# Three graph layers on one core: chunks of two tiles in place of four

## The chip, the cores and the metric

The kernel runs on one core of a Trainium2 chip. The metric is the device time of one execution in microseconds (us); less is better. The core has a matrix engine (TensorE, PE in the profile), two engines for elementwise work (VectorE, DVE, and ScalarE, ACT), GpSimd (POOL), which here issues the gathers and scatters by index, and SyncE (SP), which issues the plain transfers. Each engine works off its own list of instructions in order and waits on semaphores for the others. Operands lie in the on-chip memory SBUF; matmul results lie in PSUM, in eight banks of 512 columns.

## The reference

A graph of N = 3125 nodes with D = 128 features and 53125 arcs, sorted by destination, goes through three layers. In a layer every arc carries a message, every node takes sum, sum of squares, maximum and minimum of the messages that arrive, and a dense part with two normalisations follows:

```
msg = concatenate([h[src], h[dst]]) @ Mw.T + Mb
s1, s2, mx, mn = segment sums of msg and msg*msg, max, min, by dst
var = relu(s2/deg - (s1/deg)**2); std = sqrt(var + 1e-30)
agg = concatenate([mx, mn, std, var])
u = concatenate([h, agg, agg*(logd/4), agg*(4/logd)]) @ Uw.T + Ub
u = batch norm of u / sqrt(N), over the nodes
h = leaky_relu(u @ mix_w.T + mix_b, 0.01) + h
h = elu(layer norm of h)
```

After the third layer, out = layer norm of (x + h), by rows.

## The kernel before

The nodes are ranked by degree and lie in T = 25 tiles of 128 rows. The product p = h @ Mw[:, :D].T (with its bias) is kept in a table in HBM together with its square, one row per node, so that a layer's messages are rows gathered from the table. The first layer reads a table by node number (`p0_table`, p_by_node in the profile), the later ones a table by rank (`p_table`, p_by_rank).

**Set-up.** Degrees are counted, nodes ranked, windows of arc sources gathered and shifted (VectorE, GpSimd). Beside that, TensorE transposes x and multiplies it by the first weights, chunk by chunk (L743 to L763); ScalarE copies the transposed chunk (L951) and writes product and square (L957, L958); SP stores each chunk into `p0_table` (L489 to L492). GpSimd scatters the rows by rank (L631), SP loads them back (L496 to L500), and the first gather (L687) starts when these indices have landed and all chunks of `p0_table` are stored (L691, L692). Then x by rank is transposed and multiplied, again by chunks, for the bases of layer 0 (`project(-1, c)`, L784 to L793, L965 to L970, L1312).

**stage_a, one per layer.** GpSimd issues 387 indirect gathers in 113 groups of up to four, into a ring of R = 14 buffers in `G`; it may fill a buffer again when VectorE has compared the group that was in it (L683). ScalarE first makes the bases, by chunks (`bases`, L975 to L984: `LOW`, and a scaled sum for each tile), then begins each tile (`begin`, L1005 to L1007). VectorE folds the groups into sum, maximum and minimum (`accumulate`, L1335 to L1337), adds the node's own row (`own_rows`) and closes the tile. TensorE turns the aggregates and multiplies them by the update weights (`turn`, `update`).

**stage_b, one per layer: the dense stage.** It starts when the batch statistics of all nodes are known and runs over the chunks as a pipeline written out by hand; in step s every engine works on several chunks at once, c = s, s-1, s-2, s-3:

- TensorE: `mix` (L891, chunk s), `variances` (L898, s-1), `centre_rows` (L904, L906, s), then `project` (L778, s-2) or, in the last layer, `add_input` (L916, L919, s-2).
- ScalarE: `exponential` (L1087, s-2), `add_bias` (L1068, s), `project` (L963, s-3), `inverse_deviation` (L1080, L1082, s-1), `square_centred` (L1075, s). In the last layer `final_deviation` (L1092, L1094) stands in place of L963, and `final_norm` (L1101, one instruction per tile) follows L1082.
- VectorE: `project` (L1308, s-3) or `final_statistics` (L1572, L1575, one each per tile), `elu_plus_one` (L1565, s-2), `leak` (L1551, s), `norm` (L1556, L1559, s-1).

The chunk buffers have two places (c % 2): `cb`, `o_sb`, and two PSUM banks for each of the products that overlap. A chunk of four tiles is 512 columns, a whole bank. In layers 0 and 1 SP stores each finished chunk of p and its square into `p_table` (L558 to L562), and the first gather of the next layer waits for all these stores (L695). In layer 2 GpSimd scatters each finished tile to the output (L699), and `final_norm` waits for the scatters of the chunk two before (L1099).

The list of chunks is made in one line, and everything above that says "by chunks" runs over it:

```
    CH = [(c, min(4, T - c)) for c in range(0, T, 4)]     # L177
    NC = len(CH)
```

With four tiles a chunk there are seven, six of four tiles and one of one.

Of the kernel before, what the change touches and what calls it, by code (L numbers as in the profile page):

```python
# [72 lines left out]
def build(nc, x, src, dst, w_p, b_p, w_q, w_h, w_u, w_mix, v_cols, out):  # L73
    N, D = x.shape
    L = w_mix.shape[0]
    E = src.shape[0]
    T = -(-N // P)
# [31 lines left out]
    for t, slots in SHARED.items():  # L109
        for s, ranges in enumerate(slots):  # L110
            for lo, hi, q in ranges:
                while lo < hi:
                    c, o = divmod(filled, P)
# [60 lines left out]
    early_groups = [n for n, g in enumerate(GROUPS) if g[1] < 0]  # L174
    END = {tile_groups[t][-1]: t for t in range(T)}
    CLOSE = {tile_groups[t][-1]: t for t in range(T - 1)}
    CH = [(c, min(4, T - c)) for c in range(0, T, 4)]  # L177
    NC = len(CH)
    chunk_of = [c for c, (_, nt) in enumerate(CH) for _ in range(nt)]
    INV_N = 1.0 / N  # L180
    BN_EPS, LN_EPS, STD_EPS, SLOPE, DELTA = 1e-5, 1e-5, 1e-30, 0.01, 4.0

    ctx = ExitStack()
    with ctx:
# [3 lines left out]
        def sem(name):  # L188
            return ctx.enter_context(nc.semaphore(name))
# [96 lines left out]
        o_sb = carve(2 * 4 * D).rearrange("p (b f) -> p b f", b=2)  # L286
# [96 lines left out]
        base_ready = Signal(sem("bases_ready"), NC)  # L383
# [67 lines left out]
        f_out = [sem(f"outputs_scattered{i}") for i in range(2)]  # L451

        def rows_out(c):

            return 16 * sum(CH[i][1] for i in range(c % 2, c + 1, 2))

        block = ctx.enter_context(nc.Block())

        def hot(t):
            return slice(t * P, (t + 1) * P)  # L460

        def cols(c):
            t0, nt = CH[c]
            return slice(t0 * P, (t0 + nt) * P)
# [6 lines left out]
        def _(sp):  # L471
# [16 lines left out]
            sp.wait_ge(s_info, 1)  # L488
            for c, (t0, nt) in enumerate(CH):  # L489
                sp.wait_ge(s_p0, c + 1)  # L490
# [26 lines left out]
            for t, _, lo, hi, q, c, o in PARTS:  # L517
                sp.dma_start(shared_index[o:o + hi - lo, c, :], by_rank[t * P + lo:t * P + hi, q:q + 2])\
                    .then_inc(s_sidx, 16)
# [5 lines left out]
            def shared_rows(l):  # L525

                sp.wait_ge(shared_in.sem, shared_in.at(l, 16 * NOV))
                if l == 0:
                    sp.wait_ge(s_firstp, 16 * len(SHARED))
                else:  # L530
                    sp.wait_ge(p_stored.sem, p_stored.at(l - 1, 16 * NC))
                for n, (t, _, _, _) in enumerate(GROUPS):
                    if not shared_slots[n]:
                        continue
                    if n >= R:
                        sp.wait_ge(dve_used.sem, dve_used.at(l, n - R + 1))
                        if l == 0:
                            sp.wait_ge(rank_kept.sem, rank_kept.at(l, kept_to[n - R]))
                    for i, s in enumerate(shared_slots[n]):
                        at = own_slots[n] + i  # L540
                        for lo, hi in OWN[t, s]:
                            sp.dma_start(G[lo:hi, n % R, at, 0:2 * D], p_table[t * P + lo:t * P + hi, :])\
                                .then_inc(brought[n].sem, 16)
                        for _, _, lo, hi, _, c, o in (p for p in PARTS if p[:2] == (t, s)):
                            sp.dma_start(G[lo:hi, n % R, at, 0:2 * D], shared[o:o + hi - lo, c, 0:2 * D])\
                                .then_inc(brought[n].sem, 16)

            for l in range(L - 1):
# [8 lines left out]

                for c, (t0, nt) in enumerate(CH):  # L558
                    sp.wait_ge(p_copied.sem, p_copied.at(l, c + 1))
# [10 lines left out]
        def _(pool):  # L570
# [48 lines left out]
            for b, (t0, t1) in enumerate(BATCHES):  # L619
                for t in range(t0, t1):  # L620
                    g.indirect_dma_start(win_i[:, t, :], None, windows,  # L621
                                         bass.IndirectOffsetOnAxis(ap=row_i[:, t:t + 1], axis=0),
                                         bounds_check=NW - 1, oob_is_err=False).then_inc(s_wing[b], 16)
# [3 lines left out]
            for b, (t0, t1) in enumerate(BATCHES):  # L627
                pool.wait_ge(s_ready, b + 1)
                pool.sem_inc(s_turn, 1)
                for t in range(t0, t1):  # L630
                    g.indirect_dma_start(rank_dram, bass.IndirectOffsetOnAxis(ap=rank_i[:, t:t + 1], axis=0),  # L631
                                         rows[:, t, :], None, bounds_check=NP - 1,
                                         oob_is_err=False).then_inc(s_rowd, 16)
# [29 lines left out]
            def gather(l):  # L663

                for n, (t, _, k0, _) in enumerate(GROUPS):
                    table, w = (p_table, 2 * D) if l else (p0_table, W)
                    if n == tile_groups[2][0]:
                        if l == 0:
                            pool.wait_ge(s_sidx, 16 * len(PARTS))
                        if l == 1:  # L670
                            pool.wait_ge(s_skept, 1)
                        for c in range(NOV):
                            g.indirect_dma_start(shared[:, c, 0:w], None, table,
                                                 bass.IndirectOffsetOnAxis(ap=shared_index[:, c, 0:1], axis=0))\
                                .then_inc(shared_in.sem, 16)
                    if n == R:
                        if l == 0:
                            pool.wait_ge(s_extra, 1)
                            pool.sem_inc(s_turn, 1)
                        extras(l)  # L680
                    if n >= R:

                        pool.wait_ge(dve_used.sem, dve_used.at(l, n - R + 1))  # L683
                        if l == 0:
                            pool.wait_ge(rank_kept.sem, rank_kept.at(l, kept_to[n - R]))
                    for j in range(own_slots[n]):
                        g.indirect_dma_start(G[:, n % R, j, 0:w], None, table,  # L687
                                             bass.IndirectOffsetOnAxis(ap=index[:, t, k0 + j:k0 + j + 1], axis=0))\
                            .then_inc(gathered[n % R].sem, 16)
# [3 lines left out]
            for l in range(L):  # L693
                if l:
                    pool.wait_ge(p_stored.sem, p_stored.at(l - 1, 16 * NC))  # L695
                gather(l)
            for t in range(T):
                pool.wait_ge(f_done, t + 1)
                g.indirect_dma_start(out, bass.IndirectOffsetOnAxis(ap=index[:, t, NODE:NODE + 1], axis=0),  # L699
                                     o_sb[:, (t // 4) % 2, (t % 4) * D:(t % 4 + 1) * D], None,  # L700
                                     bounds_check=N - 1, oob_is_err=False).then_inc(f_out[(t // 4) % 2], 16)
            for c in (NC - 2, NC - 1):
                pool.wait_ge(f_out[c % 2], rows_out(c))

# [2 lines left out]
        def _(pe):  # L707
# [35 lines left out]
            for s in range(NC + 1):  # L743
# [7 lines left out]
                c = s - 1  # L751
# [101 lines left out]
            def update(l, t):  # L853
                z = ps[:, 4, 0:3 * D]
                if t == 0:
                    pe.wait_ge(w_ready.sem, w_ready.at(l, 1))
                if t % 4 == 0:
                    pe.wait_ge(base_ready.sem, base_ready.at(l, t // 4 + 1))
                if t >= 1:
                    pe.wait_ge(u_ready.sem, u_ready.at(l, t))  # L860
                mm(z, hT[:, hot(t)], w_own[:, :], start=True, stop=False)  # L861
                pe.wait_ge(agg_copied.sem, agg_copied.at(l, t + 1))
                for i in range(4):
                    ins = mm(z, aggT[:, t % 2, i * D:(i + 1) * D], w_u_sb[:, i, :], start=False, stop=i == 3)  # L864
                ins.then_inc(z_done.sem, 1)
# [7 lines left out]
            def stage_a(l):  # L873
                own_weights(l)
                for t in range(T):
                    if t == 0 and l < L - 1:
                        weight_sums(l)
                    if t == T - 1:
                        update_last(l)
                    else:  # L880
                        turn(l, t)
                        update(l, t)
                    turn_update(l, t)
                    if t == 1:
                        lend(l)
# [248 lines left out]
        def _(dve):  # L1134
# [239 lines left out]

            def own_rows(l, n):
                t = GROUPS[n][0]
                if t % 4 == 0:
                    dve.wait_ge(base_ready.sem, base_ready.at(l, t // 4 + 1))
                dve.wait_ge(dve_used.sem, dve_used.at(l, n + 1))
                ch.step(TT(run[:, 0, :], run[:, 0, :], base[:, t, S1:S2 + 1, :].rearrange("p a d -> p (a d)"), ALU.add))  # L1380
                if t:
                    ch.step(TT(top[:, 0, :], top[:, 0, :], base[:, t, TOP, :], ALU.max))
                    ch.step(TT(low[:, 0, :], low[:, 0, :], base[:, t, LOW, :], ALU.min))
                ch.wait()
# [245 lines left out]
```

## Time and profile before

| | |
|---|---|
| median of 3 runs | 1804.22 us (1802.66 to 1804.8) |
| the profiled execution's own time | 1803.16 us |
| its span in the profile | 1801.4 us |
| POOL busy in the span | 1220.6 us (68%) |
| DVE busy | 1099.0 us (61%) |
| PE busy | 674.4 us (37%) |
| ACT busy | 464.6 us (26%) |
| first gathers of layers 0 and 1 | at 130.50 and 679.75 us of the span |

The profile gives one execution. Times are counted from the span's start. The timeline shows each instruction's start and duration, its engine and line, what it writes and reads, and in brackets how long its engine had been idle and what ended that. A line with several instructions in a row is merged (x4). The busy time of POOL in L687 is that of issuing a gather, not of the transfer.

### The profile page before, as it was taken

The page shows a single profiled execution, that of the slowest core. Times are in us where ns is not written, and L with a number is a line of the kernel's source. Part 1 is how long each engine was busy: PE and PEld are TensorE (multiplying, and loading weights), DVE is VectorE, ACT ScalarE, POOL GpSimd, SP SyncE. Part 2 cuts the span into 40 slices and gives each one's busy share as a digit, 9 for nine tenths or more (in the row PEclk, how much of TensorE's full clock was granted, in tenths as well). Part 3 has the DMA queues.
Part 4 walks back from the last instruction along what each step waited for, and adds up shares of the span by engine and source line. Part 5 has one row for each costly group of instructions (what it writes and reads, how often), then busy time and mean ns, then how long its engine had stood idle before and what let it go on. Part 6 is the DMA issues. An engine that isn't in the chain of part 4 may idle for free. (4 is left out here: it accounts for less than half of the span.)

```text
span 1801.4 us, 10333 instructions
## 1 busy us (share of the span) xinstructions
PE 674.4 (37%) x2106; PEld 388.1 (22%) x2106; DVE 1099.0 (61%) x2142; ACT 464.6 (26%) x1025; POOL 1220.6 (68%) x1356
## 2 busy tenths in 40 slices
PE   5534543433221272343333222273433342222164
PEld 5413221221110141221211111131221121111022
DVE  8833767666556653667766555654576666555654
ACT  0116222222211156222211111147222221111135
POOL 3567777777777706777777777705777777777725
PEclk9996776666656695766656666676666666666678
DMA  7156444334444324443333333314444333333311
GB/s 73 35 145 174 117 120 114 106 108 108 109 111 105 103 78 117 118 120 114 105 108 108 108 108 108 105 61 122 121 119 116 105 108 108 108 108 107 105 39 36
DMA packets 98721, 188.61 MB, mean 105 GB/s; under 512 B 34326, under 2 KB 58598, under 8 KB 98654
## 3 DMA queue, kind: packets, MB, share of 16 engines
q0 software_dynamic: 59968, 160.68, 31.8%
q1 hardware_dynamic: 38691, 27.30, 6.3%
q14 instruction: 47, 0.39, 0.1%
q8 instruction: 15, 0.25, 0.1%
HBM read 169.15 MB, written 16.29 MB: 103 GB/s over the span
## 5 line engine op out<-in xcount | busy, mean ns | idle before, releaser
L687 POOL DMA_INDIRECT G<-p_by_rank,index x774 | 733.0, 947 | 340.6 <-issue 232.2
L1335 DVE TENSOR_TENSOR ps<-ps,G 128x1024 f32<-128x1024 f32 (+3 forms) x237 | 264.9, 1118 | 478.8 <-ACT ps L1007 292.9
L687 POOL DMA_INDIRECT G<-p_by_node,index x387 | 366.9, 948 | 124.6 <-issue 114.0
L849 PE MATMUL ps<-wide_ident,agg 128*128 128x128 f32 x288 | 80.3, 434 | 849.8 <-ACT agg L1020 849.8
L864 PE MATMUL ps<-w_u_sb,aggT 128*128 128x384 f32 x576 | 280.1, 646 | 0.0
L849 PEld LDWEIGHTS ps<-wide_ident,agg 128*128 128x128 f32 x288 | 51.5, 217 | 865.1 <-ACT agg L1020 865.1
L864 PEld LDWEIGHTS ps<-w_u_sb,aggT 128*128 128x128 f32 x576 | 157.0, 273 | 146.5 <-issue 75.2
L1013 ACT ACTIVATE msq<-tot,rdeg 128x128 f32<-128x128 f32 x75 | 30.1, 401 | 553.3 <-DVE tot L1471 537.0
L1337 DVE TENSOR_TENSOR ps<-ps,G 128x512 f32<-128x512 f32 (+3 forms) x237 | 150.1, 633 | 0.0
L1336 DVE TENSOR_TENSOR ps<-ps,G 128x512 f32<-128x512 f32 (+3 forms) x237 | 150.0, 633 | 0.0
L861 PE MATMUL ps<-w_own,hT 128*128 128x384 f32 x144 | 107.1, 847 | 0.0
L1471 DVE TENSOR_REDUCE tot<-ps 128x256 f32<-128x1024 f32 x72 | 88.2, 1225 | 2.5
L1005 ACT ACTIVATE ps<-G 128x1024 f32<-128x1024 f32 x72 | 73.5, 1021 | 7.0 <-DMA G<-p_by_rank,index 7.0
L871 PE MATMUL ps<-wide_ident,u_sb 128*128 128x128 f32 x75 | 25.4, 338 | 127.3 <-DVE u_sb L1503 127.3
L1501 DVE SCALAR_TENSOR_TENSOR u_sb<-ps,amp,u_sb 128x128 f32<-128x128 f32 x75 | 26.3, 351 | 75.6 <-ACT u_sb L1039 73.7
L1039 ACT ACTIVATE u_sb<-ps 128x128 f32<-128x128 f32 x75 | 20.7, 276 | 196.6 <-PE ps L864 185.8
L1033 ACT ACTIVATE aggT<-ps 128x512 f32<-128x512 f32 x72 | 43.0, 597 | 91.0 <-PE ps L849 91.0
L621 POOL DMA_INDIRECT base<-windows,row_i x25 | 26.8, 1072 | 48.1 <-DVE row_i L1183 40.8
L1045 ACT ACTIVATE uT<-ps,v_sb 128x128 f32<-128x128 f32 x75 | 27.4, 365 | 108.6 <-PE ps L871 108.6
L1020 ACT ACTIVATE agg<-agg,eps_std 128x128 f32<-128x128 f32 x75 | 30.1, 401 | 96.6 <-DVE agg L1496 96.6
L699 POOL DMA_INDIRECT out_h<-G,index x25 | 25.1, 1003 | 41.1 <-ACT G L1101 35.3
L1475 DVE TENSOR_REDUCE agg<-ps 128x128 f32<-128x512 f32 x72 | 49.0, 680 | 0.0
(240 smaller groups left out, 1253.5 us busy)
## 6 DMA issues: line engine op xcount, KB each, us to landing
G<-p_by_rank,index POOLq DMA_INDIRECT x774, 2.8
G<-p_by_node,index POOLq DMA_INDIRECT x387, 2.8
p_by_rank<-base SPq DMA_DIRECT2D x12, 512.0 KB, 2.9
p_by_node<-G SPq DMA_DIRECT2D x6, 514.0 KB, 3.7
w_u_sb<-in_w_u SPq DMA_DIRECT2D x3, 768.0 KB
x_r<-rows_by_rank SPq DMA_DIRECT2D x1, 1600.0 KB, 8.4
p_by_rank<-base SPq DMA_DIRECT2D x12, 128.0 KB, 3.3
windows<-src_pad SPq DMA_DIRECT2D x1, 1118.0 KB, 22.8
```

The lines of the kernel that those rows point to most:

```text
L687: g.indirect_dma_start(G[:, n % R, j, 0:w], None, table, bass.IndirectOffsetOnAxis(ap=index[:, t, k0 + j:k0 + j + 1], axis=0))\
L849: ins = nc.tensor.transpose(ps[:, 2, i * D:(i + 1) * D], agg[:, t % 2, i * D:(i + 1) * D], ident[:, :])
L861: mm(z, hT[:, hot(t)], w_own[:, :], start=True, stop=False)
L864: ins = mm(z, aggT[:, t % 2, i * D:(i + 1) * D], w_u_sb[:, i, :], start=False, stop=i == 3)
L1005: f(run, G[:, n % R, :, 0:2 * D], ACT.Copy)
L1013: f(msq[:, t % 2, :], tot[:, t % 2, 0:D], ACT.Square, scale=rdeg[:, t:t + 1]).then_inc(mean_sq.sem, 1)
L1033: f(aggT[:, t % 2, :], ps[:, 2, :], ACT.Copy).then_inc(agg_copied.sem, 1)
L1335: TT(run[:, 0:nk, :], run[:, 0:nk, :], G[:, n % R, 0:nk, 0:2 * D], ALU.add)
L1336: TT(top[:, 0:nk, :], top[:, 0:nk, :], here, ALU.max)
L1337: TT(low[:, 0:nk, :], low[:, 0:nk, :], here, ALU.min).then_inc(dve_used.sem, 2 if j == 1 else 1)
L1471: sums = v.tensor_reduce(tot[:, t % 2, :], run.rearrange("p k f -> p f k"), AX.X, ALU.add)
L1475: least = v.tensor_reduce(agg[:, t % 2, D:2 * D], low.rearrange("p k d -> p d k"), AX.X, ALU.min)
```

## The change

Chunks hold two tiles in place of four: twelve chunks of two tiles and one of one. The last chunk is one tile in both. Four places that had the four written out now ask the list. All work by chunks changes with it: each such instruction handles 256 columns in place of 512, there are 13 of each in place of 7, and each chunk's semaphore steps and stores become 13 too. Instructions that go by tiles stay as they are. The output buffer `o_sb` and the chunk buffers `cb` keep two places, each now half filled.

```diff
-    CH = [(c, min(4, T - c)) for c in range(0, T, 4)]
+    CH = [(c, min(2, T - c)) for c in range(0, T, 2)]
...
             for t in range(T):
+                c = chunk_of[t]
                 pool.wait_ge(f_done, t + 1)
                 g.indirect_dma_start(out, bass.IndirectOffsetOnAxis(ap=index[:, t, NODE:NODE + 1], axis=0),
-                                     o_sb[:, (t // 4) % 2, (t % 4) * D:(t % 4 + 1) * D], None,
-                                     bounds_check=N - 1, oob_is_err=False).then_inc(f_out[(t // 4) % 2], 16)
+                                     o_sb[:, c % 2, (t - CH[c][0]) * D:(t - CH[c][0] + 1) * D], None,
+                                     bounds_check=N - 1, oob_is_err=False).then_inc(f_out[c % 2], 16)
...
-                if t % 4 == 0:
-                    pe.wait_ge(base_ready.sem, base_ready.at(l, t // 4 + 1))
+                if t == CH[chunk_of[t]][0]:
+                    pe.wait_ge(base_ready.sem, base_ready.at(l, chunk_of[t] + 1))
...
-                if t % 4 == 0:
-                    dve.wait_ge(base_ready.sem, base_ready.at(l, t // 4 + 1))
+                if t == CH[chunk_of[t]][0]:
+                    dve.wait_ge(base_ready.sem, base_ready.at(l, chunk_of[t] + 1))
```

## Rows read from the trace of the kernel before

**Rows 1.** Waits of POOL: who waited for whom, us in total, times, longest.
```profile
POOL G L687 <- issue: 346.2, 1136, 0.3
POOL G L687 <- DMA p_by_rank<-base: 105.3, 2, 53.2
```

**Rows 2.** Timeline of the first dense stage: start, us, engine, line, shapes.
```profile
642.60 0.69 ACT L1068 ACTIVATE G<-ps,mix_bias 128x512 f32<-128x512 f32 x1 [1.91 <-DVE mix_bias L1546]
...
668.62 0.35 ACT L1068 ACTIVATE G<-ps,mix_bias 128x128 f32<-128x128 f32 x1
...
679.75 0.95 POOL L687 DMA_INDIRECT G<-p_by_rank,index  x1 [52.13 <-DMA p_by_rank<-base]
```

**Rows 3.** Timeline, one steady step of that stage, ACT and DVE.
```profile
659.91 0.69 ACT L1068 ACTIVATE G<-ps,mix_bias 128x512 f32<-128x512 f32 x1
...
660.50 0.62 ACT L963 ACTIVATE base<-base 128x512 f32<-128x512 f32 x1
...
661.02 0.68 ACT L1080 ACTIVATE G<-ps,eps_ln 128x512 f32<-128x512 f32 x1
...
661.73 0.63 ACT L1082 ACTIVATE G<-G 128x512 f32<-128x512 f32 x1
...
662.39 0.75 DVE L1556 SCALAR_TENSOR_TENSOR hT<-ps,v_sb,G 128x512 f32<-128x512 f32 x1 [1.06 <-ACT G L1082]
...
663.18 0.49 DVE L1559 TENSOR_SCALAR G<-hT,v_sb 128x512 f32<-128x512 f32 x1
...
663.70 0.63 ACT L1087 ACTIVATE G<-G 128x512 f32<-128x512 f32 x1 [0.55 <-DVE G L1559]
...
664.30 0.69 ACT L1068 ACTIVATE G<-ps,mix_bias 128x512 f32<-128x512 f32 x1
```

**Rows 4.** Timeline of the stage's end, the same lines on one tile.
```profile
673.93 0.35 DVE L1556 SCALAR_TENSOR_TENSOR hT<-ps,v_sb,G 128x128 f32<-128x128 f32 x1 [0.45 <-ACT G L1082]
...
674.64 0.31 ACT L1087 ACTIVATE G<-G 128x128 f32<-128x128 f32 x1 [0.74 <-DVE G L1559]
```

**Rows 5.** Busy us (instructions) of PE, PEld, DVE, ACT, POOL; PEclk, DMA share, GB/s.
```profile
656.00:668.00 12.00, 12.00 (x48) 6.61 (x47) 8.35 (x15) 9.76 (x17) 0.00 (x0) 1.00 0.36 131
668.00:677.00 9.00, 4.42 (x27) 3.17 (x25) 6.51 (x14) 5.89 (x14) 0.00 (x0) 0.97 0.34 117
```

**Rows 6.** Timeline of the last dense stage, with one steady step and the scatters.
```profile
1741.55 0.69 ACT L1068 ACTIVATE G<-ps,mix_bias 128x512 f32<-128x512 f32 x1 [1.91 <-DVE mix_bias L1546]
...
1755.41 0.69 ACT L1068 ACTIVATE G<-ps,mix_bias 128x512 f32<-128x512 f32 x1 [1.42 <-PE ps L891]
...
1756.00 0.75 DVE L1565 SCALAR_TENSOR_TENSOR hT<-hT,beta_up,G 128x512 f32<-128x512 f32 x1
...
1757.40 1.12 PE L906 MATMUL ps<-G,centre 128*128 128x512 f32 x2 [0.32 <-DVE G L1551]
...
1758.98 1.02 POOL L699 DMA_INDIRECT out_h<-G,index  x1 [32.52 <-ACT G L1101]
...
1760.32 0.89 DVE L1572 BATCH_NORM_STATS2 fstats<-ps 128x6 f32<-128x128 f32 x4 [1.25 <-PE ps L919]
...
1761.78 0.75 DVE L1565 SCALAR_TENSOR_TENSOR hT<-hT,beta_up,G 128x512 f32<-128x512 f32 x1 [0.16 <-DVE fmv L1575]
...
1774.34 0.49 PE L906 MATMUL ps<-G,centre 128*128 128x128 f32 x2 [1.20 <-DVE G L1551]
...
1791.68 0.98 POOL L699 DMA_INDIRECT out_h<-G,index  x1 [0.30 <-issue]
```

**Rows 7.** Timeline: set-up stores, first gather, VectorE's first group, one in layer 1.
```profile
80.41 24.75 SPq L491 DMA_DIRECT2D p_by_node<-G  x7
...
130.50 1.00 POOL L687 DMA_INDIRECT G<-p_by_node,index  x1 [6.89 <-DMA index<-rows_by_rank]
...
165.64 1.23 DVE L1335 TENSOR_TENSOR ps<-ps,G 128x1024 f32<-128x1024 f32 x1 [11.82 <-ACT ps L1007]
...
723.86 0.97 DVE L1335 TENSOR_TENSOR ps<-ps,G 128x768 f32<-128x768 f32 x1 [7.77 <-DMA G<-p_by_rank,index]
```

## The prediction, written before the change was run

> **What bounds the kernel now.** I read the wait table first, engine by engine. GpSimd (POOL) issues 1161 gathers in three layers, and between two of them it is idle for 0.3 us, its own pitch, and never for more. It waits long only twice, 105.3 us in all, for the stores of the table p_by_rank [rows 1]. So the kernel is three gather phases at a fixed pace, joined by two dense stages (stage_b of layers 0 and 1) in which POOL stands still, and closed by a third dense stage that writes the output. Work that lies beside the gathers costs nothing; what lengthens a dense stage is paid in full.
>
> Then I read the timeline of the first dense stage. From the first mix bias (L1068) to that of the last chunk pass 642.60 to 668.62 = 26.02 us, and to the first gather of the next layer another 11.13 us [rows 2]. The 26.02 us are six chunk steps. One step in the steady part closes as a ring over ScalarE and VectorE: L1068, L963, L1080, L1082, then L1556 and L1559 on VectorE, L1087, and L1068 of the next chunk, 659.91 to 664.30 = 4.39 us [rows 3]. Every link in it waits for the one before, so the step is a sum of latencies. TensorE also has no gap there: it is busy 12.00 us of 12.00 [rows 5]. Two limits meet at 4.39 us, and the forecast hangs on which of them falls less when chunks are halved.
>
> The last stage has its own step: L1565 to L906, on to L1572, and back to L1565, 1756.00 to 1761.78 = 5.78 us for four tiles. Its 25 output scatters take 0.98 us and an idle 0.30 each, run from 1758.98 and the last begins at 1791.68 [rows 6].
>
> **What two tiles cost in place of four.** The same L1087 takes 0.63 us for four tiles and 0.31 for one, so a tile is worth 0.107 us on ScalarE and the rest, 0.2 us, is per instruction. L1556 takes 0.75 and 0.35, so 0.133 us a tile on VectorE [rows 3, 4]. Halving a chunk therefore takes 0.21 us off a ScalarE instruction and 0.27 off a VectorE one, far less than half. L1559 (0.49 us) has the same columns but is a shorter instruction; its cut lies between nothing and 0.27, and I take 0.13.
>
> **The step of the middle stages.** On the ring lie five ScalarE instructions (L1068, L963, L1080, L1082, L1087: 5 x 0.213 = 1.07 us) and two of VectorE (0.27 + 0.13 = 0.40). 4.39 - 1.47 = 2.92 us for two tiles, where half of the old step would be 2.19. A second ring, L1068, L1551, L906, L778, the next L891 and back, comes out shorter: the old one also fits in 4.39, and it loses 0.21 + 0.27 on ScalarE and VectorE and 3 x 0.42 on TensorE (L906 falls from 1.12 to 0.49 us with three tiles fewer, 0.21 a tile [rows 6]), so 2.65. TensorE's own work halves to 2.2. The first ring is the longest and I take 2.92, with 2.65 and 3.26 as ends: below, the second ring; above, the cut of L1559 and of one ScalarE link at nothing.
>
> **The sum of a middle stage.** There are 12 steps between the first and last L1068 in place of six. The first has no finished chunk to carry yet; it lies between half of the old mean (26.02 / 6 / 2 = 2.2) and 2.92, I take 2.5. 2.5 + 11 x 2.92 = 34.6 us against 26.02: +8.6. The first L1068 waits for a bias product that stands behind the first L891 on TensorE; half of L891's columns is at most 0.43 us, so -0.4. The last chunk is one tile before and after, so only the second-last gets shorter in the drain: there ScalarE still does L963 twice, L1080, L1082 and L1087 (5 x 0.21) and VectorE L1556, L1559 and L1308 (0.27 + 0.13 + 0.27): -1.7. The last store to p_by_rank is the same one-tile store; its landing stays. Seven more stores go onto SP's queue, where only the next weights and the shared rows stand behind them; SP issues a store in a fraction of a step, so nothing piles up. One middle stage: 8.6 - 0.4 - 1.7 = +6.5 us, two of them **+13.0 us**. The ends of the step, 2.65 and 3.26, make this +7 and +20.
>
> **The last stage.** L1565 to L906 is 1.40 us and holds L1565 and L1551 of VectorE: 1.40 - 0.53 = 0.87. L906 to L1572 is 2.92 us and holds L906, L916 and L919 at 0.21 us a tile: 2.92 - 6 x 0.21 = 1.66. L1572 to L1565 is 1.46 us for four statistics and four aggregates. With two of each it falls by something between nothing and a half (0.73); four statistics take 0.89 us [rows 6], so two go for some 0.4, and I take 0.55 with the aggregates: 0.91. The step is 3.44 us for two tiles, and two scatters need 2 x 1.28 = 2.56, so POOL no longer sets the pace.
>
> The fill gets shorter. Before, the first scatter comes 17.43 us after the first L1068, of which 3.57 after the fourth L1068 [rows 6]. After: first L1068 0.4 us earlier, three steps of 2.5, 2.9 and 3.2, then 3.57 less three ScalarE cuts = 2.9: first scatter at 1741.55 - 0.4 + 8.6 + 2.9 = 1752.65, 6.3 us sooner. From there to the last scatter are 12 steps: nine while new chunks still enter, 9 x 3.44 = 31.0, and three in which the pipeline drains, between 2.56 (POOL's pace) and 3.44, I take 2.56 since the drain drops most of the ring: 7.7. 1752.65 + 31.0 + 7.7 = 1791.35 against 1791.68: **-0.3 us**, ends -3 (a step 0.3 us shorter) and +4 (0.2 us longer, and a drain at 3.44). Only two chunks of output are held, and before a third is written their scatters must have landed. That wait covers half the tiles it did; it shows in the old trace too, and stays under two steps of 3.44 us as long as two scatters and their landing take less than 6.9 us.
>
> **What is hidden.** The set-up's table (p_by_node) is stored from 80.41 on for 24.75 us, and the first gather starts at 130.50, after a chain of POOL and DMA work that has no chunks in it [rows 7]. Seven stores in 24.75 us are a pitch of 4.1. Six more at that pitch would end near 130, and the first gather would wait for the last to land, which I put at one or two pitches, 4 to 8 us. But a step of two tiles holds half of the matmuls, so the pitch falls towards 2.1; I expect the stores to end under 6 us later than at 105, inside the 25 us of cover: nothing. The bases (L979, L980 and their like) get two more short instructions per extra chunk, 6 x 2 x 0.2 = 2.4 us, before VectorE's first group. VectorE runs ahead of need: in layer 1 it already waits 7.77 us for a gather at 723.86 [rows 7]. In layer 0 its first group starts at 165.64, and POOL asks for that buffer only after 14 groups, 58 gathers of 1.25 us from 130.50, at 203: 35 us of cover, zero cost. If it were gone, the set-up would add 3 to 5 us. The more frequent waits for the bases in stage_a find their chunks finished long before, as they are all written ahead of the first group.
>
> **The clock.** TensorE's granted clock was 1.00 in the steady part, and still 0.97 in the stage's drain, where it was busy 4.42 us of 9 [rows 5]. After the change TensorE has 2.2 us of work in 2.92, denser than that drain, so I count the 2.4 GHz level. The Trainium skill, page "TensorE: Matmul & The Clock Gate", section "A second HAM failure mode: psum-queue depth-cycling", says that short idle gaps between groups of matmuls can make the clock swing between its two levels; by that rule the sum would be the second rival below, and the row of the drain speaks against it.
>
> **The sum.** 13.0 - 0.3 = +12.7 us on the profiled run of 1803.16 us (span 1801.4) = 1815.9. That run lies 1.06 us under the median of 1804.22, so I forecast **1817 us**. The ends of the terms (+7 to +20, -3 to +4), which need not fall together, give 1809 to 1826.
>
> **Rivals.** (1) Faster: the ring over ScalarE and VectorE has slack that the trace hides, and TensorE is the limit. For: it is busy all through 656 to 668. Then a middle step is 2.19 us, a middle stage 12 x 2.19 - 26.0 - 2.1 = -1.8 us, and in the last stage the scatters start near 1751 and run at POOL's pace, 24 x 1.28, to 1782: about -10. Sum -13, 1791 us. It decides from a middle step below 2.34 us. Against: the seven links of [rows 3] leave no gap. 5%, with 4% for something between it and the forecast.
> (2) Far slower: the clock falls to 1.2 GHz. A middle step then is TensorE's 2 x 2.2 = 4.4 us, +1.5 x 12 = 18 us a stage, and the last about 20: 1873 us if all through, 1845 if half the time. For: the new gap in each step, which the old steady part did not have. 6%.
> (3) The set-up's cover is gone: +4 to +8 by the above, 1821 to 1825 us. 4%; it lies in the range.
>
> **How the numbers follow.** The forecast's own case has 81%, and its time is the predicted one. 1809 to 1826 takes in it and the third rival and leaves out some 18%. 0.2%, about what a measurement can tell from no change, is 3.6 us: faster 0.05, same 0.04, slower 0.91.
>
> **What would show it.** Right: first gathers of layers 1 and 2 each about 6.5 us later after their first L1068, L1068 to L1068 at 2.9 us, the first scatter some 6 us sooner but no gain at the last, scatters in pairs with gaps, unchanged gather phases. Wrong: a step near 2.2 with TensorE without gaps (rival 1), a granted clock near 0.5 in the steady part (rival 2), POOL idle over 0.3 us in a gather phase or a first gather after 131 us (rival 3).

## The result, and the profile after

| | before | after |
|---|---|---|
| median (8 runs each, on the same chip) | 1804.17 us | 1814.01 us |
| lowest and highest | 1802.66 to 1804.90 | 1811.80 to 1815.16 |
| the profiled execution's own time (span) | 1803.16 (1801.4) | 1817.78 (1816.1) |
| first mix bias to first gather, layers 1 and 2 | 37.15, 36.82 | 42.99, 43.04 |
| first mix bias to first and to last scatter, last stage | 17.43, 50.13 | 12.19, 51.33 |

The ratio is 1.0053 (95%: 1.0042 to 1.0064), so 9.8 us more. In after, the lines below L697 carry a number one higher (L1068 is L1069, L687 stays). A stage is measured here from its first mix bias, so that it doesn't hold what comes before.

GpSimd first, as before. The waits of POOL after the change (who waited for whom, us in total, times, longest):

```profile
POOL G L687 <- issue: 346.5, 1137, 0.3
POOL G L687 <- DMA p_by_rank<-base: 117.8, 2, 59.2
```

The gathers still follow each other at POOL's own pitch, and the two long waits are 12.5 us longer together than in [rows 1]. Nothing else was added to the gather phases.

The first dense stage of after in the timeline, beside [rows 2]:

```profile
642.91 0.47 ACT L1069 ACTIVATE G<-ps,mix_bias 128x256 f32<-128x256 f32 x1 [2.10 <-DVE mix_bias L1547]
...
646.01 0.47 ACT L1069 ACTIVATE G<-ps,mix_bias 128x256 f32<-128x256 f32 x1 [0.47 <-PE ps L892]
...
677.05 0.35 ACT L1069 ACTIVATE G<-ps,mix_bias 128x128 f32<-128x128 f32 x1
...
685.90 0.95 POOL L687 DMA_INDIRECT G<-p_by_rank,index  x1 [58.66 <-DMA p_by_rank<-base]
```

First to last mix bias take 34.14 us in place of 26.02, +8.12; from there to the gather 8.85 in place of 11.13, -2.28. Layer 2's stage differs by 0.05 us from this one.

One steady step of that stage, beside [rows 3], ScalarE and VectorE:

```profile
660.03 0.46 ACT L1069 ACTIVATE G<-ps,mix_bias 128x256 f32<-128x256 f32 x1
...
660.38 0.40 ACT L964 ACTIVATE base<-base 128x256 f32<-128x256 f32 x1
...
660.69 0.47 ACT L1081 ACTIVATE G<-ps,eps_ln 128x256 f32<-128x256 f32 x1
...
661.19 0.42 ACT L1083 ACTIVATE G<-G 128x256 f32<-128x256 f32 x1
...
661.64 0.48 DVE L1557 SCALAR_TENSOR_TENSOR hT<-ps,v_sb,G 128x256 f32<-128x256 f32 x1 [0.66 <-ACT G L1083]
...
662.15 0.35 DVE L1560 TENSOR_SCALAR G<-hT,v_sb 128x256 f32<-128x256 f32 x1
...
662.54 0.42 ACT L1088 ACTIVATE G<-G 128x256 f32<-128x256 f32 x1 [0.39 <-DVE G L1560]
662.86 0.46 ACT L1069 ACTIVATE G<-ps,mix_bias 128x256 f32<-128x256 f32 x1
```

The same seven links follow each other again, 2.83 us from start to start (the following steps 2.84). Each link lost what the row with one tile had promised, about 0.21 us on ScalarE (0.63 to 0.42 for L1088) and 0.27 and 0.14 on VectorE.

Windows of after (busy us and instructions of PE, PEld, DVE, ACT, POOL; granted clock, DMA share, GB/s): the stage's start, its steady part, its drain, and the last stage's steady part, beside [rows 5]:

```profile
643.00:645.00 2.00, 1.85 (x5) 0.94 (x5) 0.42 (x1) 0.38 (x1) 0.00 (x0) 0.50 0.00 0
645.00:647.00 2.00, 2.00 (x8) 1.24 (x6) 0.42 (x1) 1.16 (x3) 0.00 (x0) 0.66 0.00 0
660.00:675.00 15.00, 12.84 (x63) 9.63 (x62) 10.60 (x28) 12.05 (x34) 0.00 (x0) 1.00 0.26 89
675.00:683.00 8.00, 5.21 (x26) 4.26 (x26) 5.00 (x14) 5.14 (x15) 0.00 (x0) 0.84 0.28 98
1765.00:1795.00 30.00, 24.66 (x123) 19.69 (x124) 21.27 (x78) 26.78 (x79) 16.37 (x17) 1.00 0.11 35
```

TensorE is no longer full: 12.84 of 15 us, so 2.43 of each 2.84 (12.84 / 15 x 2.84). In the steady parts its clock is the 2.4 GHz level; the stage begins at 1.2 GHz (0.50).

The last stage in the timeline, beside [rows 6]: first and fourth mix bias, first scatters, one steady step, last scatter:

```profile
1754.97 0.47 ACT L1069 ACTIVATE G<-ps,mix_bias 128x256 f32<-128x256 f32 x1 [2.10 <-DVE mix_bias L1547]
...
1764.16 0.47 ACT L1069 ACTIVATE G<-ps,mix_bias 128x256 f32<-128x256 f32 x1 [0.42 <-PE ps L892]
...
1767.16 1.02 POOL L700 DMA_INDIRECT out_h<-G,index  x1 [28.58 <-ACT G L1102]
...
1768.48 1.00 POOL L700 DMA_INDIRECT out_h<-G,index  x1 [0.30 <-issue]
...
1770.49 0.98 POOL L700 DMA_INDIRECT out_h<-G,index  x1 [1.00 <-ACT G L1102]
...
1782.18 0.48 DVE L1566 SCALAR_TENSOR_TENSOR hT<-hT,beta_up,G 128x256 f32<-128x256 f32 x1 [0.16 <-DVE fmv L1576]
...
1783.06 0.70 PE L907 MATMUL ps<-G,centre 128*128 128x256 f32 x2 [0.55 <-DVE G L1552]
...
1784.67 0.50 DVE L1573 BATCH_NORM_STATS2 fstats<-ps 128x6 f32<-128x128 f32 x2 [0.31 <-PE ps L920]
...
1785.61 0.48 DVE L1566 SCALAR_TENSOR_TENSOR hT<-hT,beta_up,G 128x256 f32<-128x256 f32 x1 [0.16 <-DVE fmv L1576]
...
1806.30 0.98 POOL L700 DMA_INDIRECT out_h<-G,index  x1 [0.30 <-issue]
```

The step is 3.43 us: 0.88 from L1566 to L907, 1.61 on to L1573 and 0.94 back to L1566. Scatters now come in pairs with about 1 us between the pairs: POOL waits for ScalarE (L1102) nearly to the end. Before, it waited after the first group only ahead of the next three (0.68, 0.68 and 0.85 us idle), and from 1776.18 on it set the pace. First to last scatter is 39.14 us (32.70 before), and the first comes 5.24 us sooner after the stage's first mix bias.

The set-up of after, beside [rows 7] (SP's stores, merged, and the first gather):

```profile
77.54 31.30 SPq L491 DMA_DIRECT2D p_by_node<-G  x13
...
130.46 1.00 POOL L687 DMA_INDIRECT G<-p_by_node,index  x1 [6.83 <-DMA index<-rows_by_rank]
```

Thirteen stores end at 108.84, 3.7 us later than the seven did, and the first gather starts where it did.

By stages the two profiles differ by 5.84 + 6.22 + 1.20 = 13.3 us. The spans differ by 14.7: the stretches from a layer's first gather to the next first mix bias were 1.4 us longer in sum in this execution of after (512.45, 512.90 and 513.13 against 512.10, 513.09 and 511.89). That execution is also 3.8 us above the median of its kernel. More on this below.

### The profile page after: what moved, and what is told of

Its sections match the earlier page's. It is cut to its first block and busy times, and to the rows that moved or that the text cites. A ratio compares the mean times of both kernels' runs of the same rounds, so it can differ in the third digit from the quotient of the medians.

```text
span 1816.1 us, 11083 instructions
## 1 busy us (share of the span) xinstructions
PE 692.1 (38%) x2274; PEld 424.3 (23%) x2274; DVE 1115.2 (61%) x2238; ACT 491.4 (27%) x1199; POOL 1220.4 (67%) x1356
## 5 line engine op out<-in xcount | busy, mean ns | idle before, releaser
L687 POOL DMA_INDIRECT G<-p_by_rank,index x774 | 733.0, 947 | 353.1 <-issue 232.2
L687 POOL DMA_INDIRECT G<-p_by_node,index x387 | 366.6, 947 | 124.5 <-issue 114.3
L872 PEld LDWEIGHTS ps<-wide_ident,u_sb 128*128 128x128 f32 x75 | 10.8, 143 | 166.4 <-DVE u_sb L1504 166.4
```

The lines of the kernel that those rows point to most:

```text
L687: g.indirect_dma_start(G[:, n % R, j, 0:w], None, table, bass.IndirectOffsetOnAxis(ap=index[:, t, k0 + j:k0 + j + 1], axis=0))\
L872: nc.tensor.transpose(ps[:, 7, 0:D], u_sb[:, t % 2, :], ident[:, :]).then_inc(u_turned.sem, 1)
```

## The experiments

The single list of chunks is split for most of these kernels: CHS for the set-up's table, CHB for the bases, and CHD for the dense stage of each layer with its stores or its output. `chunks` turns sizes into pairs of first tile and size. In those kernels the mix bias is L1079, the gather L696, the scatter L709 and final_norm L1112. Ratios are against the kernel before, run beside them, with 95% intervals; the stages of before are always those of its one profile.

**One part at a time.** Two tiles in the middle stages alone:

```diff
-    CH = [(c, min(4, T - c)) for c in range(0, T, 4)]
+    CHS = chunks([4, 4, 4, 4, 4, 4, 1])
+    CHB = chunks([4, 4, 4, 4, 4, 4, 1])
+    CHD = [chunks(sizes) for sizes in [[2, 2, 2, 2, 2, 2, 2, 2, 2, 2, 2, 2, 1], [2, 2, 2, 2, 2, 2, 2, 2, 2, 2, 2, 2, 1], [4, 4, 4, 4, 4, 4, 1]]]
```

> Chunks of two tiles in the dense stages of layers 0 and 1 alone; set-up, bases and the last stage keep four. Theory (the cost is the ring of latencies over ScalarE and VectorE, paid once per chunk in the two middle stages): nearly the whole of the change, +9 to +13 us on before, ratio 1.005 to 1.007; in the profile L1068 to L1068 at 2.84 us and 13 starts per middle stage, the first gathers of layers 1 and 2 some 6 us later each. Rival (the cost goes by the number of chunked instructions wherever they stand): about half, +4 to +6 us, since the other half of the split instructions lies elsewhere.

Two tiles in the last stage alone:

```diff
+    CHD = [chunks(sizes) for sizes in [[4, 4, 4, 4, 4, 4, 1], [4, 4, 4, 4, 4, 4, 1], [2, 2, 2, 2, 2, 2, 2, 2, 2, 2, 2, 2, 1]]]
```

> Chunks of two tiles in the last layer's dense stage alone. Theory (the earlier first scatter pays for the slower step): between -1 and +2 us, ratio 0.9995 to 1.001; first scatter 12 us after the first mix bias in place of 17, step 3.4 us, last scatter about 50 to 51 us after it. Rival (the slower step is paid in full, the scatters only wait more): 12 steps of 3.4 against six of 5.8, +6 us.

Two tiles in the set-up's table and the bases alone:

```diff
+    CHS = chunks([2, 2, 2, 2, 2, 2, 2, 2, 2, 2, 2, 2, 1])
+    CHB = chunks([2, 2, 2, 2, 2, 2, 2, 2, 2, 2, 2, 2, 1])
+    CHD = [chunks(sizes) for sizes in [[4, 4, 4, 4, 4, 4, 1], [4, 4, 4, 4, 4, 4, 1], [4, 4, 4, 4, 4, 4, 1]]]
```

> Chunks of two tiles in the set-up's table and in the bases alone; all three dense stages keep four. Theory (hidden beside the gathers and beside the ranking of nodes): within 1 us of before, ratio 0.9995 to 1.0005, first gather at 130.5 us and POOL idle 0.3 us at most in a gather phase. Rival (the set-up's cover is gone): +4 to +8 us, with a first gather after 134 us.

| kernel | median | ratio | middle stages | last stage |
|---|---|---|---|---|
| before | 1803.79 | 1 | 37.15, 36.82 | 50.13 |
| middle alone | 1818.32 | 1.0082 (1.0068 to 1.0096) | 42.69, 42.90 | 49.84 |
| last alone | 1805.28 | 1.0012 (1.0003 to 1.0021) | 36.89, 36.88 | 51.38 |
| set-up and bases alone | 1804.50 | 1.0005 (0.9996 to 1.0014) | 36.80, 37.17 | 50.09 |

The loss is in the middle stages. With these alone POOL's two long waits are 11.0 us longer than before, where the whole change had 12.5:

```profile
POOL G L696 <- DMA p_by_rank<-base: 116.3, 2, 59.2
```

The time of the middle stages alone, +14.5 us, lies above the 9 to 13 that were expected; more on this below. With the last stage alone the first scatter comes at 11.96 us after the first mix bias, and yet the stage is 1.25 us longer than before. Its scatters in the timeline, first and last (the first mix bias stood at 1741.42):

```profile
1753.38 1.01 POOL L709 DMA_INDIRECT out_h<-G,index  x1 [27.55 <-ACT G L1112]
...
1792.80 0.98 POOL L709 DMA_INDIRECT out_h<-G,index  x1 [0.96 <-ACT G L1112]
```

With set-up and bases alone nothing moves by more than the measurement tells; the first gather stands at 130.62 us, 0.12 off [rows 7].

**The ring cut.** If the step is the ring, then taking ScalarE's project (L964) out of it must shorten the step, and if TensorE sets it, nothing may change. The edit moves it behind the square, here in the change, further down in other kernels too:

```diff
                         add_bias(l, s)
-                    if s >= 3 and next_layer:
-                        project(l, s - 3)
...
                     if s < NC:
                         square_centred(l, s)
+                    if s >= 3 and next_layer:
+                        project(l, s - 3)
```

> The changed kernel (two tiles everywhere) with one instruction moved: ScalarE squares the finished product (L963 of before) at the end of a step, after square_centred, in place of between add_bias and inverse_deviation. All work is the same. Theory (the step is the ring L1068, L963, L1080, L1082, L1556, L1559, L1087): the ring loses L963's 0.31 us, until the second ring over TensorE at about 2.6 us takes over, so the middle step goes from 2.84 to 2.55 to 2.65 us and each middle stage gets 2 to 3 us shorter: -4 to -6 us against the changed kernel, +4 to +6 on before. Rival (TensorE, or the amount of work on ScalarE, sets the step): no difference from the changed kernel, +10 us on before, step 2.84.

Two tiles with the late project: 1812.65 us, ratio 1.0053 (1.0039 to 1.0067), middle stages 41.34 and 41.27. One step of it in the timeline (ScalarE, and L907 of TensorE) and its steady window:

```profile
660.04 0.47 ACT L1069 ACTIVATE G<-ps,mix_bias 128x256 f32<-128x256 f32 x1
...
661.05 0.70 PE L907 MATMUL ps<-G,centre 128*128 128x256 f32 x2 [0.20 <-DVE G L1552]
...
662.07 0.41 ACT L964 ACTIVATE base<-base 128x256 f32<-128x256 f32 x1
662.37 0.41 ACT L1088 ACTIVATE G<-G 128x256 f32<-128x256 f32 x1
662.68 0.47 ACT L1069 ACTIVATE G<-ps,mix_bias 128x256 f32<-128x256 f32 x1
```

```profile
660.00:675.00 15.00, 13.82 (x69) 10.53 (x69) 11.35 (x29) 12.39 (x35) 0.00 (x0) 1.00 0.31 107
```

The step falls from 2.84 to 2.64, and TensorE, with unchanged work, is busy in 13.82 of 15 us. So it was the ring that set 2.84, and 2.64 is what the second ring had been put at. The trace fits that ring (TensorE's one gap in the step is the 0.20 us in which L907 waits for VectorE's L1552), but does not single it out: behind L907 ScalarE's square_centred, the moved L964, L1088 and the next L1069 also follow each other without a gap. A stage gained only 1.65 and 1.77 us, and an expected gain of 4 to 6 us on the change did not come. The second and third steps took 3.42 and 2.98 us where the change had 2.87 and 2.62. TensorE's granted clock was 0.50 from 645.73 to 648.73, against 0.94 from 646.01 to 649.01 in the change. The moved instruction isn't needed for that: the dense stages of two tiles alone (below) have the same two steps in their last stage, 3.41 and 3.03 us, again at 0.50.

The change run again, beside the next three kernels, and two tiles in all three dense stages with set-up and bases left at four:

```diff
+    CHD = [chunks(sizes) for sizes in [[2, 2, 2, 2, 2, 2, 2, 2, 2, 2, 2, 2, 1], [2, 2, 2, 2, 2, 2, 2, 2, 2, 2, 2, 2, 1], [2, 2, 2, 2, 2, 2, 2, 2, 2, 2, 2, 2, 1]]]
```

> The changed kernel once more, beside dense stages of two tiles alone. Theory: +9 to +13 us on before (it measured +9.8), with each middle stage 43 us from its first mix bias to the next first gather (before 37), and the last 51.3 to the last scatter (before 50.1). What differs between executions is the time from a layer's last gather to the first mix bias, 15.2 to 17.6 us in the profiles so far, longer where TensorE's granted clock is low there; so a second profile will differ by a few us in these places and in none of the steps. Rival (the steps themselves vary): steps away from 2.84 us.

> Chunks of two tiles in all three dense stages, four in the set-up and the bases. Theory (set-up and bases are hidden, the three stages add up): the same time as the whole change within 2 us, and the sum of the two alone within 3 us. Rival (chunks of two tiles in the bases and set-up give some 4 us back, by which the whole change came out 4 us under its middle stages alone): 3 to 5 us slower than the whole change.

The change: 1815.03 us, 1.0064 (1.0050 to 1.0078), against 1803.18 before. The dense stages alone: 1813.52, 1.0053 (1.0039 to 1.0066), stages 42.99, 42.70 and 51.32. The dense stages account for the change by themselves; the difference of the two lies inside the intervals. But they come out 5.7 us under the sum of the two parts alone (14.5 + 1.5), where 3 us at most were expected.

**Other sizes.** Three tiles in the dense stages, and an uneven list:

```diff
+    CHD = [chunks(sizes) for sizes in [[3, 3, 3, 3, 3, 3, 3, 3, 1], [3, 3, 3, 3, 3, 3, 3, 3, 1], [3, 3, 3, 3, 3, 3, 3, 3, 1]]]
```

> Chunks of three tiles (eight of three and one of one) in the three dense stages, four in the set-up and the bases. Theory (the step is a fixed part plus a part by the tile, 4.39 us at four and 2.84 at two): 3.62 us a step, eight steps, first to last mix bias 28 to 29 us against 26 (before) and 34 (two tiles); 1 to 2 us more per middle stage, the last stage 0 to 2 us shorter as the first scatter comes 3 us sooner and POOL stays nearly busy: 0 to +4 us on before. Rival (a fixed cost by the number of chunks, 0.99 us for each of the six more, which fits the two tiles as well): the same step and no other sum, so what tells them apart is the step: 3.62 for the line through both, 3.3 if only TensorE's columns counted.

```diff
+    CHD = [chunks(sizes) for sizes in [[3, 4, 4, 4, 4, 4, 2], [3, 4, 4, 4, 4, 4, 2], [2, 4, 4, 4, 3, 2, 3, 3]]]
```

> Large chunks with a short first and no nearly empty last: 3,4,4,4,4,4,2 tiles in the middle stages and 2,4,4,4,3,2,3,3 in the last; set-up and bases keep four. Theory (the steady step wants full chunks, only the fill and the drain profit from short ones): a middle stage 0.5 to 1 us shorter than before, the first scatter 3 us sooner and the last stage 1.5 to 3 us shorter: -2 to -5 us on before. Rival (POOL's 25 scatters and the landing bound the last stage whatever the chunks): no difference in the last stage, -1 to 0 in all.

Three tiles: 1802.51 us, 0.9995 (0.9986 to 1.0004); uneven: 1802.47, 0.9994 (0.9985 to 1.0003). Neither can be told from before. At three tiles two neighbouring mix biases of the middle stage, and its steady window:

```profile
655.66 0.56 ACT L1079 ACTIVATE G<-ps,mix_bias 128x384 f32<-128x384 f32 x1
...
659.23 0.56 ACT L1079 ACTIVATE G<-ps,mix_bias 128x384 f32<-128x384 f32 x1
```

```profile
652.00:664.00 12.00, 11.84 (x47) 6.77 (x45) 8.90 (x18) 9.88 (x21) 0.00 (x0) 1.00 0.28 98
```

The step is 3.57 us, between 2.84 and 4.39 as the sum of latencies puts it. The middle stages cost 0.85 and 1.99 us more than at four tiles, and the last one 1.07 less. In the uneven kernel the first scatter came 2.0 us sooner than before, but from first to last scatter it took 34.40 us in place of 32.70, with steps of 5.03, 5.23 and 5.30 us where chunks of three and two came in (three tiles throughout: 4.6). The last stage gained 0.3 us and the whole missed the 2 to 5 us that were hoped for.

**Where the two limits meet.** The late project at four tiles, at three in all dense stages, and with four in the middle and three in the last; lists as above:

> The kernel before (four tiles) with the same instruction moved as in the run on two tiles: ScalarE's square of the product after square_centred. Theory (at four tiles two limits meet at 4.39 us, the ring over ScalarE and VectorE and TensorE's own work, so taking 0.5 us out of the ring frees nothing): step 4.3 to 4.4 us, between -1.5 and +1.5 us on before. Rival (the ring alone sets the step at four tiles too): step 3.9 us, about -5 us.

> Chunks of three tiles in the three dense stages, four in set-up and bases, and the square moved to the end of the step. Theory: the ring without the square (3.58 - 0.4) falls under the ring over TensorE, which is 2.64 at two tiles and 4.39 at four, so about 3.5 at three; the step falls from 3.58 to 3.5 or a little less, some 0.5 us per middle stage; -1 to -3 us on before. Rival (the first ring is all there is): step 3.2, -5 to -7 us on before.

```diff
+    CHD = [chunks(sizes) for sizes in [[4, 4, 4, 4, 4, 4, 1], [4, 4, 4, 4, 4, 4, 1], [3, 3, 3, 3, 3, 3, 3, 3, 1]]]
```

> The best of each stage so far: four tiles in the middle stages (with the square moved), three tiles in the last stage alone. Theory (a stage's cost is its own): middle stages as before, 36 to 37 us from first mix bias to first gather; the last 49.1 us from its first mix bias to the last scatter in place of 50.1: -1 to -2 us on before. Rival (the whole gain of three tiles was the clock at the start of a stage): 0.

| kernel (late project) | median | ratio | middle stages | last stage | step |
|---|---|---|---|---|---|
| before, beside these | 1804.05 | 1 | 37.15, 36.82 | 50.13 | 4.39 |
| four tiles | 1803.76 | 0.9998 (0.9989 to 1.0007) | 36.47, 36.43 | 49.83 | 4.38 |
| three tiles | 1801.76 | 0.9990 (0.9981 to 0.9999) | 37.40, 38.00 | 49.12 | 3.49 |
| four, last stage three | 1802.54 | 0.9993 (0.9984 to 1.0002) | 36.57, 36.57 | 49.19 | 4.38 |

Two neighbouring mix biases and the steady window, first at four tiles with the late project, then at three:

```profile
660.95 0.69 ACT L1068 ACTIVATE G<-ps,mix_bias 128x512 f32<-128x512 f32 x1
...
665.33 0.69 ACT L1068 ACTIVATE G<-ps,mix_bias 128x512 f32<-128x512 f32 x1
```

```profile
656.00:668.00 12.00, 12.00 (x43) 6.09 (x42) 8.99 (x14) 9.32 (x16) 0.00 (x0) 1.00 0.25 87
```

```profile
657.72 0.58 ACT L1079 ACTIVATE G<-ps,mix_bias 128x384 f32<-128x384 f32 x1
...
661.22 0.58 ACT L1079 ACTIVATE G<-ps,mix_bias 128x384 f32<-128x384 f32 x1
```

```profile
656.00:668.00 12.00, 12.00 (x53) 7.45 (x52) 9.52 (x18) 10.12 (x22) 0.00 (x0) 1.00 0.28 98
```

At four tiles the shorter ring gains nothing in the step: 4.38, TensorE full. What these stages are shorter by lies in the last step (4.17 for 4.32) and behind the last mix bias (10.81 for 11.13), and in the first of them also in the first step (4.10 for 4.30). At three, the step falls from 3.57 to 3.49 and TensorE is then full. At two it falls furthest, to 2.64, and TensorE isn't full yet. So at four tiles ring and TensorE end together, as [rows 3] and [rows 5] had it, and with smaller chunks the ring stands ever further above TensorE.

Three tiles with the late project is the one kernel whose interval lies below 1, by a hair (0.1%, 2.3 us). Its stages in the profile don't say why: the middle ones are 0.25 and 1.18 us longer than before, the last 1.01 shorter. Four tiles with three in the last stage has the better stages (-0.58, -0.25, -0.94) and a median 0.8 us higher; the two can't be told apart. What is common to all three kernels with three tiles in the last stage is a shorter last stage: 49.06 to 49.19 us, where the kernels with four tiles there took 49.83 to 50.13.

## Why the prediction held, and where it missed

The time (1814.01, again 1815.03) lies in 1809 to 1826, slower as forecast, 2 to 3 us under the 1817. By its steps:

- **The middle step.** The forecast was 2.92 from a ring of seven links; 2.84 was measured, with the same links. The late project confirms the ring as the cause: with L964 out of it the step fell, with all work unchanged. It fell to 2.64, where the second ring had been put (2.65); that it is this ring which then holds the step is likely, not shown. The rival that TensorE sets the step fell by its own sign, TensorE had gaps. Its price was off as well: TensorE's work doesn't halve, it is 2.43 us a step and not 2.19 (L907 takes 0.70 us against half of 1.12, 0.56), so twelve steps at TensorE's pace would have been 29.2 us, still more than 26.02.
- **The first step** was put at 2.5 and took 3.10: at that time TensorE ran at 1.2 GHz (0.50 from 642.91 to 646.01), a thing that the forecast had not priced. All 15 profiled stages of two tiles have 3.09 or 3.10 here, at 0.50 to 0.54; none began at 2.4 GHz, so what the clock alone costs isn't shown. The other eleven took 31.04, 2.82 each, so 34.14 in sum against a forecast of 34.6: two misses of opposite sign.
- **The first mix bias 0.4 us earlier** seems not to show: ScalarE is idle for 2.10 us ahead of it, against 1.91. But the two stand at different levels of the clock. In the 1.8 us ahead of it the granted clock was 0.50 in all three stages of after; before it was 0.92, 0.50 and 0.96. The other two cases are a stage of before at 0.50, and one of two tiles with the late project at 1.00:

```profile
1192.84 0.69 ACT L1068 ACTIVATE G<-ps,mix_bias 128x512 f32<-128x512 f32 x1 [2.96 <-DVE mix_bias L1546]
```

```profile
642.63 0.47 ACT L1069 ACTIVATE G<-ps,mix_bias 128x256 f32<-128x256 f32 x1 [1.48 <-DVE mix_bias L1547]
```

At the high level the wait falls from 1.91 to 1.48 us, the 0.43 of the forecast; at the low one from 2.96 to 2.10, twice that. The term was right for the high level, and in the profile after, the clock's level hid it.

- **The drain** was put at -1.7. From the last mix bias to the last store it is 6.85 in place of 8.28 us, -1.43. But "its landing stays" was wrong: from the issue of that same one-tile store to the first gather it is 2.00 us (683.9 to 685.90) against 2.85 (676.9 to 679.75), -0.85. The store ahead of it is half as large and further along; that this is the cause wasn't tried. One middle stage: 8.12 - 1.43 - 0.85 = +5.84. The forecast for the same stretch is +6.9 (+6.5 and the 0.4 that lie ahead of its first mix bias).
- **The landing** in the two traces, the stores of p in the first stage (L560; first and last start, and times to landing), after and then before:

```profile
L560 SPq DMA_DIRECT2D p_by_rank<-base x13: 332/360/383, 652.3 to 683.9; - x13
...
DMA to landing us min/median/max: 1.7/2.1/2.3
```

```profile
L560 SPq DMA_DIRECT2D p_by_rank<-base x7: 332/360/382, 656.8 to 676.9; - x7
...
DMA to landing us min/median/max: 2.6/2.9/2.9
```

- **The last stage** was put at -0.3 and is +1.20 (1.25 where it was changed alone), inside its ends of -3 and +4; from the first mix bias on, the forecast was +0.1. The three links of its step came as forecast (0.87, 1.66 and 0.91 us, measured 0.88, 1.61 and 0.94). First to last scatter held: 39.14 against 38.7, nine steps of 3.46 to 1798.28 and a drain of 8.02 (forecast 31.0 and 7.7). Mis-sized was the fill: 12.19 us to the first scatter where 2.5 + 2.9 + 3.2 + 2.9 = 11.5 were forecast, again with a first step of 3.10. That POOL "no longer sets the pace" misreads the old trace: while chunks entered, POOL waited there too, as shown above.
- **What is hidden** stayed hidden: the stores ended 3.7 us later, under the 6 allowed, with 25 us of cover, and the set-up with its bases alone gave 1.0005 (0.9996 to 1.0014). The third rival falls.
- **The clock** stayed at 1.00 in the steady part, where TensorE has a gap in every step, and 0.84 in the drain. The 1.2 GHz rival (1845 and more) falls. The Trainium skill, page "TensorE: Matmul & The Clock Gate", section "A second HAM failure mode: psum-queue depth-cycling", tells of a kernel in which short idle times between groups of matmuls made the clock swing; here the gaps of some 0.4 us a step (2.84 - 2.43) did not, and the low level shows only at the start of a stage and in its drain.

The sum of the stages, 13.3 us, stands close to the forecast for the same stretches (2 x 6.9 + 0.1 = 13.9); the medians moved by 9.8 and 11.9. The forecast had put nothing on the stretches ahead of the first mix biases, and these differ between executions. In the rerun's profile the stages are 13.1 us longer than before and the span only 10.7, as these stretches were 2.4 us shorter (512.05, 510.18 and 512.47). These stretches can move the total by a few us either way, so that it came out within 3 us of the forecast is in part luck. Nor do the parts add up: middle stages alone measured +14.5 us, more than the whole change, with stages that aren't longer than the change's (42.69, 42.90). Why is open; its profiled execution had 2.3 us more than before ahead of the three first mix biases.

## What to carry to other kernels

When a pipeline's step is a chain of dependent instructions over several engines, price a smaller chunk by the difference of the long and the short form of each link: what is left is the fixed part, and here it made 4.39 us at four tiles into 3.57 at three and 2.84 at two, not 2.2. Before a link is moved off such a chain, look whether another engine is full at the same step; there the cut buys nothing (four tiles), and here it bought the more, the smaller the chunk (0.08 us a step at three tiles, 0.20 at two). Price the fill of a pipeline by its own first steps and their clock, and not by the steady ones.

## What the runs showed that was not expected

The stretch between a layer's last gather and the next mix bias, with the same instructions in every kernel, isn't constant. Three windows of one execution of the change (the rerun), from last gather to first mix bias in layers 0, 1 and 2:

```profile
625.83:642.50 16.67, 7.65 (x18) 4.64 (x19) 7.54 (x27) 4.50 (x13) 0.95 (x1) 0.60 0.24 72
1180.54:1195.68 15.14, 6.18 (x18) 3.63 (x19) 7.54 (x27) 3.88 (x9) 0.95 (x1) 0.73 0.24 78
1733.59:1751.03 17.44, 8.43 (x18) 4.76 (x19) 7.54 (x27) 3.88 (x10) 0.95 (x1) 0.60 0.05 15
```

VectorE works 7.54 us in each; TensorE's 18 matmuls take 6.18 at a mean granted clock of 0.73 and 7.65 and 8.43 at 0.60, and the stretch follows. The eight update matmuls of the last tile show it alone, the timeline of layers 1 and 2:

```profile
1186.83 3.66 PE L841 MATMUL ps<-w_u_sb,aggT 128*128 128x384 f32 x8
...
1739.92 5.28 PE L841 MATMUL ps<-w_u_sb,aggT 128*128 128x384 f32 x8
```

The granted clock over just these matmuls was 0.75 and 0.52; in layer 0 they took 4.50 us at 0.61. Time multiplied by clock is 2.75 us each time: the work is the same, and the clock makes the difference. Over all profiles the stretch ran from 15.14 to 17.81 us, also within one kernel (before 15.92, 17.33 and 16.03). So up to 2.7 us a layer can hang on where the clock happens to rise, which is as much as most of the differences between the kernels near 1.000 in this study. Whether a chunk size shifts it by rule, the runs don't tell.
